# Order of query projection and scores in the slots of a cross-attention

## What was changed

In a slot of the cross-attention TensorE issues the query projection tile ahead of the scores instead of behind them. The scores then stand right ahead of the next slot's transposes. The other engines' programs are unchanged.

```diff
                     cross_values(s, b)
+                    if b < 2:
+                        q_tile(g, 6 + b)
+                    elif not last:
+                        q_tile(g + 1, b - 2)
                     if b < 6:
                         cross_scores(g, b + 2)
                     elif not last:
                         cross_scores(g + 1, b - 6)
-                    if b < 2:
-                        q_tile(g, 6 + b)
-                    elif not last:
-                        q_tile(g + 1, b - 2)
                     if last and b >= 6:
```

## The program it belongs to

```python
def _L0_xattn_ref(q, k, v, Wq, Wk, Wv, Wd):
    H, HKV, DK, DV = (32, 8, 128, 128)
    ...
    Q = (q @ Wq.T).reshape(b, s, HKV, exp, DK)
    K = (k @ Wk.T).reshape(b, s, HKV, DK)
    V = (v @ Wv.T).reshape(b, s, HKV, DV)
    scale = DK ** (-0.5)
    scores = jnp.einsum('bqhed,bkhd->bheqk', Q, K) * scale
    ...
    probs = jax.nn.softmax(scores, axis=-1)      # causal mask ahead of it
    attn = jnp.einsum('bheqk,bkhd->bqhed', probs, V)
    return attn.reshape(b, s, H * DV) @ Wd.T

x = _layernorm(x + _L0_attn_ref(x, w_qkv, w_o), axis=-1)
x = _layernorm(x + _L0_xattn_ref(x, ctx_4096, ctx_4096, Wq, Wk, Wv, Wd), axis=-1)
x = _layernorm(x + _L0_ffn_ref(x, w1, mean_w1, w2, mean_w2, w3, mean_w3), axis=-1)
```

## Where the time went without the edit

| | before |
|---|---|
| median of 3 runs | 1072.56 us (1071.39 to 1073.95) |
| span of the profiled execution | 1074.7 us |
| PE (TensorE) busy | 1004.3 us, 93% |
| DVE (VectorE) busy | 719.3 us, 67% |
| ACT (ScalarE) busy | 486.8 us, 45% |
| POOL (GpSimd) busy | 328.9 us, 31% |
| chain that ended last, share of PE | 77% |

### One profiled run, no edit

How to read it: one execution, slowest core, us unless ns; L and a number is a source line. 1 busy time by engine, 2 the same in 40 slices (tenths; PEclk the granted TensorE clock), 3 DMA queues, 4 the chain that set the end, 5 groups by cost and what they waited for, 6 DMA issues and landing times.

```text
span 1074.7 us, 17760 instructions
## 1 busy us (share of the span) xinstructions
PE 1004.3 (93%) x4850; PEld 792.2 (74%) x4850; DVE 719.3 (67%) x2407; ACT 486.8 (45%) x1527; POOL 328.9 (31%) x292
## 2 busy tenths in 40 slices
PE   7999688888878999999999999999998899999995
PEld 5877445555546888888888888888876788888884
DVE  4205778888884757666675857676668767776645
ACT  4211877777764445453534444444454222212213
POOL 0000344444451424333242433334135402212002
PEclk9999889999999999999999999999999999999998
DMA  7012200000002323232322414141403322223002
GB/s 229 14 32 68 69 30 20 20 20 20 29 31 74 118 64 119 59 119 64 93 88 63 117 54 127 44 127 54 147 1 118 117 79 79 94 101 117 0 0 78
DMA packets 67732, 77.74 MB, mean 72 GB/s; under 512 B 4336, under 2 KB 47472, under 8 KB 67696
## 3 DMA queue, kind: packets, MB, share of 16 engines
q1 hardware_dynamic: 67696, 77.31, 22.7%
HBM read 75.19 MB, written 2.10 MB: 72 GB/s over the span
## 4 chain that ended last, share of the span: by engine, by line
PE 77%; issue 7%; DVE 7%; POOL 4%; ACT 2%; DMA 1%; DVEq 0%; POOLq 0%; SPq 0%; ACTq 0%
PE bank L364 22%; PE bank L366 21%; PE bank L365 21%; PE bank L588 5%; POOL prob L982 3%; PE bank L598 2%; PE bank L488 2%; PE bank L496 2%; DVE prob L1179 1%; POOL q_tok L1000 1%; DVE wd_l L1324 1%; DVE pT_l L1329 1%; PE bank L517 1%; ACT prob L807 1%; PE bank L519 1%
## 5 line engine op out<-in xcount | busy, mean ns | idle before, releaser
L982 POOL TENSOR_TENSOR prob<-prob,rinv 128x512 f32<-128x512 f32 x128 | 138.1, 1079 | 228.5 <-DVE rinv L1189 228.5
L807 ACT ACTIVATE prob<-prob,nbias 128x128 f32<-128x128 f32 x512 | 198.4, 394 | 21.0 <-DVE nbias L1183 20.9
L1179 DVE CUSTOM_DVE_ANT_0 prob<-bank,consts 128x128 f32<-128x128 f32 x512 | 117.7, 286 | 0.6 <-issue 0.6
L778 ACT ACTIVATE qc<-bank 128x512 f32<-128x512 f32 x64 | 38.3, 598 | 172.6 <-PE bank L366 172.5
L364 PE MATMUL bank<-xnT_h,wq_h 128*128 128x512 f32 x256 | 105.9, 414 | 2.1 <-ACT xnT_h L763 1.5
L364 PE MATMUL bank<-wd_h,aT_h 128*128 128x512 f32 x256 | 106.5, 416 | 0.9 <-DVE aT_l L1334 0.5
L366 PE MATMUL bank<-xnT_h,wq_l 128*128 128x512 f32 x256 | 100.6, 393 | 0.0
L366 PE MATMUL bank<-wd_h,aT_l 128*128 128x512 f32 x256 | 100.5, 393 | 0.0
L365 PE MATMUL bank<-xnT_l,wq_h 128*128 128x512 f32 x256 | 100.4, 392 | 0.0
L365 PE MATMUL bank<-wd_l,aT_h 128*128 128x512 f32 x256 | 100.0, 390 | 0.0
L807 ACT ACTIVATION_READ_ACCUMULATOR prob<-prob,nbias 128x1 f32 x512 | 98.6, 193 | 0.0
(11 more groups left out here) (140 smaller groups left out, 2363.7 us busy)
## 6 DMA issues: line engine op xcount, KB each, us to landing
cw<-fw_dram SPq DMA_DIRECT2D x56, 192.0 KB, 2.7
cm<-fm_dram SPq DMA_DIRECT2D x56, 192.0 KB, 2.9
fw<-fw_dram SPq DMA_DIRECT2D x21, 512.0 KB, 3.6
fm<-fm_dram SPq DMA_DIRECT2D x21, 512.0 KB, 4.5
wq_r<-wq_dram SPq DMA_DIRECT2D x32, 256.0 KB, 2.9
wd_r<-wd_dram SPq DMA_DIRECT2D x32, 256.0 KB, 3.4
wkv_r<-wkv_dram SPq DMA_DIRECT2D x8, 512.0 KB, 3.3
cT_r<-ctxT_dram SPq DMA_DIRECT2D x8, 256.0 KB, 5.5
```

The source lines that it names most:

```text
L807: a = act.activation(prob[:, i, e, :], prob[:, i, e, :], ACT.Exp, bias=nbias[:, i, e:e + 1], scale=scale, accum_out=rsum[:, i, e:e + 1])
L982: pool.tensor_tensor(prob[:, i], prob[:, i], bcast(rinv[:, i, :], P, True), ALU.mult)\
L1179: m = dve.tensor_tensor_reduce(prob[:, i, e, :], score_bank[:, bass.ts(e, P)], cmask, 1.0, -3.4e38, ALU.add, ALU.max, rmax[:, i, e:e + 1])
```

## Expected

The prediction took TensorE, busy without a break through the cross-attention, as the bound, so any new wait counts. Net losses of 25 us (six middle groups), 2.5 us (first) and 1.5 us (last), together 29 us, gave 1101 us, range 1089 to 1108.

## On the chip

New time over old: 1.0336, so slower.

| | before | after |
|---|---|---|
| median | 1073.26 us, 4 runs (1071.39 to 1074.31) | 1109.54 us, 4 runs (1106.44 to 1110.29) |
| ratio | | 1.0336, 95% interval 1.0317 to 1.0355 |
| span of the profiled execution | 1074.7 us | 1104.7 us (its own time 1106.44 us) |

The kernel became 36.3 us slower, outside the predicted range. The two profiled spans differ by only 30.0 us: the execution of before enters the cross-attention 6.2 us later, and ahead of it shows a lower granted clock (0.86 against 0.93 from 100 to 150 us, 0.97 against 1.00 from 300 to 350 us). So the stages are compared: from the transposes of the first slot to those of the last takes 471.6 us before and 507.3 us after, 35.7 us more. That is the result but for 0.6 us.

The account below looks back on a forecast made before the run.

Parts of the forecast that it names:

- That TensorE would stall on VectorE's work behind the late scores: Cross-attention slots: the value products could start 4.0 us behind the transposes, against 3.2 us before.
- The slot behind wd_l: Slot where the four wd_l also stand ahead of the values: mask to values ends at 6.4 us, about 2.5 us more.
- Three slots of a group with a wq cast: Middle-group slots where VectorE's chain delays the value products: 0.8 us lost in each of three.
- That vg_l would take 1.35 us beside GpSimd's wq_l and so push pT_l out: VectorE's value split: vg_l takes 1.35 us beside wq_l; first mask to end of vg_l 3.0 us, then pT_l 0.7 us.
- A saving of 0.09 us in each slot: TensorE's slow first fp32r product behind f32 work, once instead of twice a slot: about 5.5 us over some 60 slots.
- The sum: Whole cross-attention: losses less savings over the middle, first and last groups, together 29 us.
- The six middle groups: Middle groups of the cross-attention: each loses 2.5 + 3 x 0.8 and gains 8 x 0.09, 4.2 us each, 25 us.
- The first group: First group of the cross-attention: loses 4 x 0.8 less 0.7, 2.5 us.
- The last: Last group of the cross-attention: a loss of 1.5 us, an estimate.
- The rival: VectorE's chain hides behind the output projection and only the saving is left: 1067 us; chance of faster 0.05.

## Review

### Why the prediction was wrong

The main cause is VectorE's fixed order. The change made the scores of the next slot but one end beside the next slot's transposes, so that their masking starts 0.2 to 0.4 us behind the start of those, about 2.5 us later than before. VectorE masks those scores before it forms wd_l (the rest of the output weights, in one slot of a group), casts wq (a query weight tile, in four slots), splits the values (vg_h and their rest vg_l) and forms pT_l (the rest of the transposed probabilities). TensorE's output projection waits for wd_l and its value products for pT_l. Its waits for these two rose from 7.8 to 35.3 us between 380 and 900 us of the span. With only the masking moved to the end of VectorE's slot the changed kernel took 1072.79 us, the time of the kernel before (1073.48 us), against 1109.54 us.

- **That TensorE would stall on VectorE's work behind the late scores: right.** The direction, the engine and the wait of the value products for pT_l were named. The wait of the output projection for wd_l itself, 11.0 us in 7 waits, was not: the prediction had wd_l only as a link of the chain to pT_l. The total missed by its sizes: it said 1101 us, at most 1108, and measured were 1109.54 us.
- **The slot behind wd_l, predicted 2.5 us longer: right.** It grew from 8.43 to 10.86 us, 2.4 us, and the value products start 6.4 us behind the transposes, as worked out. The wait for wd_l did not spoil this, since the chain to pT_l ends later: behind the late output projection TensorE still waits 1.25 us for it. With wd_l ahead of the masking it took 8.58 us, and the kernel 1093.42 us.
- **Three slots of a group with a wq cast, predicted 0.8 us each: mis-sized.** They grew by 0.97, 1.05 and 0.80 us, together 2.8 instead of 2.4 us. Two pieces are visible in the trace. The first value product takes 0.50 us when it had to wait, and the three take 0.80 us instead of 0.68 us to the next product. And the first mask starts 0.37 us behind the transposes in two of the slots and 0.21 us in the third; in the first group, which is straight-line program, it is 0.21 us everywhere and the slots take 8.27 to 8.28 us. Why two of the loop's slots are later was not isolated.
- **That vg_l would take 1.35 us beside GpSimd's wq_l and so push pT_l out: right.** With the values split ahead of the wq cast vg_l took 0.29 us and the kernel 1082.54 us, 27.0 us less. The Trainium skill, "SBUF — State Buffer", section "SBUF: two separate sides", says that VectorE and GpSimd share one pair of ports as an exclusive lock, taken for a whole instruction, and that a VectorE instruction with two SBUF inputs needs it against a GpSimd instruction that reads SBUF. The trace agrees: vg_l, with both inputs in SBUF, ends 0.14 us behind wq_l (679.31 against 679.17 us), while pT_l, with one input in PSUM, takes 0.68 us beside it.
- **A saving of 0.09 us in each slot, about 5.5 us in all: wrong, and with the waits gone it measured nothing.** This is the step that failed outright, and the largest term of the miss: the predicted sum without its saving gives 29 + 6 x 0.72 + 0.7, 34 us, or 1107 us, inside the predicted range. The prediction saw that the first long product behind f32 work takes 0.48 instead of 0.39 us, that this happened twice in a slot, and that it would now happen once. It left out that a transpose behind the scores also starts later: 0.88 us behind their start, where the long product started after 0.80 us. With VectorE's masking last, TensorE's new order took 1072.79 us and its old order 1072.75 us, and a group of eight slots 60.91 and 60.94 us.
- **The sum.** The six middle groups lost 5.25 us each instead of 4.2 us, 31.5 instead of 25 us: 0.7 us of the difference is the missing saving, 0.4 us the three slots. The first group lost 3.1 instead of 2.5 us, again the missing saving of 0.7 us (its four slots grew by 0.76 to 0.79 us, as predicted 0.8). The last, estimated at 1.5 us, lost 1.0 us.
- **The rival, that VectorE's chain would hide behind the output projection and leave 1067 us: wrong.** The projection covers 3.2 us behind the transposes and the chain needs 4.0 us. Even where it was made short enough, the time was not below that of before.

In the trace the step behind the scores looks like this: the weight loads (PEld) and products around one such boundary, before the change and after it.

```profile
644.27 1.08 PEld L588 LDWEIGHTS bank<-kT,qc 128*128 128x128 f32 x8
644.50 1.05 PE L588 MATMUL bank<-kT,qc 128*128 x8
645.27 0.19 PEld L364 LDWEIGHTS bank<-xnT_h,wq_h 128*128 128x128 f32 x1
645.30 0.48 PE L364 MATMUL bank<-xnT_h,wq_h 128*128 128x512 f32 x1
```

```profile
683.28 1.08 PEld L588 LDWEIGHTS bank<-kT,qc 128*128 128x128 f32 x8
683.51 1.05 PE L588 MATMUL bank<-kT,qc 128*128 x8
684.28 0.47 PEld L598 LDWEIGHTS bank<-consts,prob 128*128 128x128 f32 x4
684.39 0.60 PE L598 MATMUL bank<-consts,prob 128*128 128x128 f32 x4
```

In both orders the next weight load starts 0.77 us behind the start of the scores. A long product follows its load by 0.03 us, and the product behind it comes 0.32 us later instead of 0.23 us; a transpose follows its load by 0.11 us. Either way the boundary costs about 0.09 us. The Trainium skill, "TensorE: Matmul & The Clock Gate", section "Back-to-back issue gap", says that in a stream of loads and products the spacing is set by both together, and gives about 131 ns for 512 columns. Here long products start every 0.23 us, and the measurement decides; that the load is the cause of the 0.09 us was not tested by a run of its own.

### What to carry to other kernels

Before a producer's work is moved later within a slot, list what the consumer engine does in program order behind that input, and add it up to the next thing the producer waits for; here that list took 3.7 us and began 0.3 us into a window of 3.2 us. If a late input is wanted, move its consumer to the end of that engine's slot in the same change. And count a saving at a boundary only after pricing the boundary that replaces it.

### What was not expected of the hardware

- The cost of going from f32 work to the next work on TensorE was not tied to a change of type: from the start of the eight score instructions it was 0.80 us to an fp32r product and 0.88 to 0.89 us to an f32 transpose.
- A wait cost about 0.3 us more than the idle time that the profile shows for it: slots with idle times of 0.66, 0.76 and 0.50 us grew by 0.97, 1.05 and 0.80 us. Products that don't wait start 0.23 us after one another though each is shown with 0.39 us, and this overlap of 0.16 us is lost; and the product that waited took 0.50 instead of 0.39 us, which made the three value products 0.80 instead of 0.68 us long. In a middle group four more waits with 4.1 us more idle time made the group 5.25 us longer.
- The same contention shows at another place: with the values split first, one vg_l in a later slot met GpSimd's subtraction for the weight statistics, took 0.99 instead of 0.29 us and again ended 0.14 us behind it (693.39 against 693.25 us); that slot took 7.71 us.
- TensorE's granted clock stayed at 1.00, its level of 2.4 GHz, from 400 to 800 us of the changed kernel, with waits of up to 1.6 us in them.
